# The last layer's scores, down projections and last projection from rounded high and low parts

### What is the reference?

```python
xn = _layernorm(x, axis=-1)
x = x + _L1_attn_ref(xn, ...) + _L1_ffn_ref(xn, ...)
# attention to 32 fixed patterns, 16 heads
A = sparsemax(scale * einsum('blhe,bshe->bhls', xn @ Wq + bq, keys))
out = einsum('bhls,bshd->blhd', A, values).transpose(0, 2, 1, 3).reshape(B, L, H * D) @ Wo + bo
# eight experts, selected rows only, and a shared MLP of two halves
y = silu(x @ gw.T) * (x @ uw.T) @ dw.T
out = out + where(sel[:, None], y * wmean, 0)
```

### What was edited?

The hidden rows, the rows for the scores, the down weights (before, float32), the score weights, the rows of the last projection and its weights are each cut into a rounded high part and a low part (the rest), and multiplied in three terms: high by high, high by low, low by high. In the last layer ScalarE writes the high parts and GpSimd subtracts the low parts; VectorE no longer makes the low part of the chunk's rows. The sort's last stage and the running sum are recast, with the sum over pairs. The experts' mean weights are applied in the hidden multiplication and no more to the down weights. The weights pass through HBM from the attention stage and are cut in mixing, whose steps are reordered. In finish ScalarE writes the high part and VectorE the low part of the turned rows.

```diff
             def scores(c, t):
...
-                for k in range(EC):
-                    ins = pe.matmul(pZ[:], xT_score[:, k, t, :], s["to_scores"][:, k, :],
-                                    start=(k == 0), stop=(k == EC - 1))
+                steps = [(a, b, k) for a, b in TERMS for k in range(EC)]
+                for a, b, k in steps:
+                    ins = pe.matmul(pZ[:], xT_score[a][:, k, t, :], s[f"to_scores{b}"][:, k, :],
+                                    start=(a, b, k) == steps[0], stop=(a, b, k) == steps[-1])
...
             def down(c, i):
-                pe.wait_ge(h_ready, MLPS * c + i + 1)
+                pe.wait_ge(h_high, MLPS * c + i + 1)
...
                 for t in range(TPC):
-                    ins = pe.matmul(pD[t // 2][:, t % 2, :], h[i % 2][:, t * P:(t + 1) * P], s["down"][:, ORDER[i], :],
-                                    start=False,
+                    for b in range(2):
+                        pe.matmul(pD[t // 2][:, t % 2, :], h_parts[i % 2][0][:, t * P:(t + 1) * P],
+                                  s[f"down{b}"][:, ORDER[i], :], start=False, stop=False)
+                pe.wait_ge(h_low, MLPS * c + i + 1)
+                for t in range(TPC):
+                    ins = pe.matmul(pD[t // 2][:, t % 2, :], h_parts[i % 2][1][:, t * P:(t + 1) * P],
+                                    s["down0"][:, ORDER[i], :], start=False,
                                     stop=(i == MLPS - 1 and t % 2 == 1))
...
+            def high_hidden(c, i):
+                act.wait_ge(h_ready, MLPS * c + i + 1)
+                act.copy(h_parts[i % 2][0][:], h[i % 2][:]).then_inc(h_high, 1)
...
+        @block.gpsimd
+        def _(pool):
+            def score_lows(c, k):
+                pool.wait_ge(score_cols, COLS * c + k + 1)
+                pool.tensor_tensor(score_view(1, k), score_rows(c, k), score_view(0, k).bitcast(F32),
+                                   ALU.subtract).then_inc(score_low, 1)
+            def low(c):
+                pool.wait_ge(score_cols, COLS * (c + 1))
+                wait(pool, up_made, MLPS * (c - 1))
+                pool.tensor_tensor(xp[c % 2][:, 1].rearrange("p k (t n) -> p k t n", t=2),
+                                   xT[:, 2 * c:2 * c + 2].rearrange("p t k n -> p k t n"),
+                                   xp[c % 2][:, 0].bitcast(F32).rearrange("p k (t n) -> p k t n", t=2),
+                                   ALU.subtract).then_inc(x_low, 1)
+            def low_hidden(c, i):
+                pool.wait_ge(h_high, MLPS * c + i + 1)
+                pool.tensor_tensor(h_parts[i % 2][1][:], h[i % 2][:], h_parts[i % 2][0][:].bitcast(F32),
+                                   ALU.subtract).then_inc(h_low, 1)
...
+            for c in range(NCH):
+                for i in range(MLPS):
+                    low_hidden(c, i)
+                    if c + 1 < NCH and i < EC:
+                        score_lows(c + 1, i)
+                    if c + 1 < NCH and i == LOW:
+                        low(c + 1)
...
             def threshold(c, step):
...
                 if step == 0:
-                    dve.tensor_tensor_scan(run[:], seg[:], top[:], 0.0, ALU.mult, ALU.add).then_inc(sort_step, 1)
+                    dve.tensor_tensor(tops[:, :, 0], pairs[:, :, 0], pairs[:, :, 1], ALU.add).then_inc(sort_step, 1)
                 elif step == 1:
+                    dve.tensor_tensor(smaller, pairs[:, :, 0], pairs[:, :, 1], ALU.min).then_inc(sort_step, 1)
+                elif step == 2:
+                    dve.tensor_tensor_scan(tops[:, :, 1], seg[:], tops[:, :, 0], 0.0, ALU.mult,
+                                           ALU.add).then_inc(sort_step, 1)
+                elif step == 3:
+                    dve.tensor_tensor(tops[:, :, 0], tops[:, :, 1], smaller, ALU.subtract).then_inc(sort_step, 1)
...
@@ finish
+            def low(t, u):
+                dve.wait_ge(hT_high, t + 1)
+                wait(dve, o_made, t - 1)
+                dve.tensor_tensor(hT[u][1][:], pT[u][:], hT[u][0][:].bitcast(F32), ALU.subtract).then_inc(hT_low, 1)
```

More of the change, by code:

```diff
@@ L124, in latents @@
         sin = sb("sin", [P, S])
-        x = [s["down"][:, u * TPC:(u + 1) * TPC] for u in range(2)]
+        x = [sb(f"x{u}", [P, TPC, E])[:] for u in range(2)]
         stats = sb("stats", [P, TPC, 6])
@@ L535, in attention @@
         FAR = float(1 << 20)
+        down_raw = sb("down_raw", [P, NX + SI // I1, E])
+        scores_raw = sb("scores_raw", [P, EC, H * NPAT])
         def half(i):
@@ L707, in _ @@
                     max_store(n + 1, 0, PER_A * (n + 1) + M0_SLOT + 2)
+                if n == 0:
+                    sp.wait_ge(mlp_kept, KEPT * MLPS)
+                    sp.dma_start(d["down_raw"], down_raw[:]).then_inc(pats_in, 16)
+                    sp.wait_ge(act_step, at_act["to_scores1"])
+                    sp.dma_start(d["scores_raw"], scores_raw[:]).then_inc(pats_in, 16)
+            sp.wait_ge(pats_in, 48)
             assert HPAIRS % 3 == 1
@@ L883, in mlp_copy @@
                 act.wait_ge(turned, 2 * e + 2)
-                act.copy(s["down"][:, e], pD.rearrange("p k n -> p (k n)")).then_inc(mlp_kept, 1)
+                act.copy(down_raw[:, e], pD.rearrange("p k n -> p (k n)")).then_inc(mlp_kept, 1)
             act.wait_ge(pe_step, at_pe["pats"])
@@ L904, in _ @@
                 act.wait_ge(pe_step, at_pe[f"fold{k}"])
-                st.did(act.copy(columns(s["to_scores"][:, k], E), pQ))
+                st.did(act.copy(columns(scores_raw[:, k], E), pQ))
                 mlp_copy(4 + k)
@@ L1661, in mixing @@
         consts_in = sem("consts_in")
+        raw_in = sem("raw_in")
         x_in = [sem(f"x_in{u}") for u in range(NR)]
@@ L1677, in mixing @@
         SUMS, NORM = 5, 8
+        FIRST = 3
         x_rows = d["x"].rearrange("b (t w p) e -> (b t) p w e", p=P, w=2)
@@ L1684, in wait, with weights @@
                 eng.wait_ge(sm, v)
+        def weights(a, t):
+            i = t - FIRST
+            if 0 <= i < EC:
+                return s[f"to_scores{a}"][:, i], scores_raw[:, i]
+            if EC <= i < EC + NX + SI // I1:
+                return s[f"down{a}"][:, i - EC], down_raw[:, i - EC]
+            return None
         block = ctx.enter_context(nc.Block())
@@ L1698, in _ @@
                 load(t)
+            sp.dma_start(scores_raw[:], d["scores_raw"]).then_inc(raw_in, 16)
+            sp.dma_start(down_raw[:], d["down_raw"]).then_inc(raw_in, 16)
             for t in range(STEPS):
@@ L1720, in _, with turn @@
         def _(pe):
-            def project(t):
+            def turn(t):
                 u = t % 2
@@ L1728, in project @@
                 ins.then_inc(aT_made, 1)
+            def project(t):
+                u = t % 2
                 wait(pe, sums, SUMS * (t - 2) + 1)
@@ L1758, in _ @@
             pe.wait_ge(consts_in, 32)
-            for t in range(STEPS + 2):
+            turn(0)
+            for t in range(STEPS + 3):
                 if t < STEPS:
                     project(t)
-                if t >= 2:
+                if t + 1 < STEPS:
+                    turn(t + 1)
+                if 2 <= t < STEPS + 2:
                     route(t - 2)
-                    logits(t - 2)
+                if t >= 3:
+                    logits(t - 3)
         @block.scalar
@@ L1787, in columns @@
                 act.copy(xT[:, t], pT[u][:]).then_inc(xnT_ready, 1)
+            turned(0)
             for t in range(STEPS + 2):
-                if t < STEPS:
-                    turned(t)
+                if t == FIRST:
+                    act.wait_ge(raw_in, 32)
+                if weights(0, t):
+                    act.copy(*weights(0, t))
+                if t + 1 < STEPS:
+                    turned(t + 1)
+                if t >= 2:
+                    columns(t - 2)
                 if 1 <= t <= STEPS:
                     normal(t - 1)
-                if t >= 2:
-                    columns(t - 2)
         @block.vector
@@ L1861, in _ @@
             dve.wait_ge(consts_in, 32)
-            for t in range(STEPS + 3):
+            BEHIND = 4
+            for t in range(STEPS + BEHIND):
                 if t < STEPS:
                     total(t, 0)
-                if t >= 3:
-                    choose(t - 3, 0)
+                if weights(1, t):
+                    dve.wait_ge(aT_ready, t + 2)
+                    (low, raw), (high, _) = weights(1, t), weights(0, t)
+                    dve.tensor_tensor(low, raw, high.bitcast(F32), ALU.subtract)
+                if t >= BEHIND:
+                    choose(t - BEHIND, 0)
                 if t < STEPS:
                     total(t, 1)
-                if t >= 3:
-                    choose(t - 3, 1)
+                if t >= BEHIND:
+                    choose(t - BEHIND, 1)
                 if t < STEPS:
                     total(t, 2)
-                if t >= 3:
-                    choose(t - 3, 2)
+                if t >= BEHIND:
+                    choose(t - BEHIND, 2)
```

(136 more changed lines are left out.)

43 lines of the change are left out of this document (20 added, 23 removed).

### What does the profiler show before the change?

How to read it: one execution, slowest core, us unless ns; L and a number is a source line. 1 busy time by engine, 2 the same in 40 slices (tenths; PEclk the granted TensorE clock), 3 DMA queues, 4 the chain that set the end, 5 groups by cost and what they waited for, 6 DMA issues and landing times. The chain is left out here.

```text
span 2151.5 us, 35048 instructions
## 1 busy us (share of the span) xinstructions
PE 1975.7 (92%) x11857; PEld 1195.0 (56%) x11874; DVE 1539.6 (72%) x3465; ACT 1036.2 (48%) x2246; POOL 514.7 (24%) x932
## 2 busy tenths in 40 slices
PE   7869999999999999999889999995779999999998
PEld 3333233333333333333289999994546777777776
DVE  6879888788888778888145333323569999999993
ACT  3436667666766667777744444442331222221112
POOL 4654123322222222222223333335500000000000
PEclk9989999999999999999989999996789999999999
DMA  5555111111111111110123222215420000000005
GB/s 193 188 170 214 44 39 57 56 39 33 35 37 37 43 43 43 43 43 11 50 76 116 90 89 88 89 40 150 140 74 1 20 20 20 20 20 20 1 10 171
DMA packets 111781, 143.69 MB, mean 67 GB/s; under 512 B 12153, under 2 KB 96769, under 8 KB 111233
## 3 DMA queue, kind: packets, MB, share of 16 engines
q1 hardware_dynamic: 87248, 98.09, 14.2%
q0 software_dynamic: 10400, 31.47, 4.3%
q10 hardware_dynamic: 13968, 12.06, 1.7%
HBM read 85.10 MB, written 56.10 MB: 66 GB/s over the span
## 5 line engine op out<-in xcount | busy, mean ns | idle before, releaser
L854 ACT ACTIVATE at_wt<-at_B 128x512 f32<-128x512 f32 (+3 forms) x1280 | 607.4, 538 | 269.6 <-PE at_B L953 255.3
L1259 DVE TENSOR_REDUCE at_piece_max<-at_A 128x1 f32<-128x512 f32 x768 | 488.3, 683 | 75.7 <-PE at_A L934 71.7
L971 PE MATMUL at_O<-at_wt,at_v 128*32 128x512 f32 (+3 forms) x2560 | 318.0, 549 | 0.0
L754 POOL TENSOR_SCALAR_AFFINE_SELECT at_wt<-at_wt 128x128 f32<-128x128 f32 x512 | 147.8, 294 | 644.5 <-ACT at_wt L854 635.7
L1256 DVE CUSTOM_DVE_ANT_0 at_junk<-at_A,s_hide 128x128 bf16<-128x128 f32 (+3 forms) x512 | 230.5, 487 | 73.2 <-PE at_A L934 72.6
L1474 PE MATMUL ex_H<-ex_xT,ex_w_in 128*128 128x256 f32 x1920 | 248.0, 286 | 4.0 <-DVE ex_xT L1581 4.0
L1474 PEld LDWEIGHTS ex_H<-ex_xT,ex_w_in 128*128 128x128 f32 x1920 | 237.2, 193 | 4.4 <-DVE ex_w_out L1586 4.4
L1595 DVE TENSOR_TENSOR ex_h<-ex_act_a,ex_H 128x256 f32<-128x256 f32 x160 | 66.9, 418 | 212.9 <-ACT ex_act_a L1523 212.8
L2160 ACT ACTIVATE l_act_g<-l_G 128x512 f32<-128x512 f32 x80 | 47.9, 599 | 298.9 <-PE l_G L2074 241.3
L934 PE MATMUL at_A<-s_k,s_q 96*128 96x512 bf16 (+2 forms) x480 | 165.2, 361 | 25.2 <-PEq L104 9.6
L1516 POOL TENSOR_TENSOR ex_hT<-ex_h,ex_hT 128x256 fp32r<-128x256 f32 x160 | 123.2, 775 | 254.5 <-ACT ex_hT L1527 254.5
(11 more groups left out here) (271 smaller groups left out, 2787.2 us busy)
## 6 DMA issues: line engine op xcount, KB each, us to landing
buf<-at_room POOLq DMA_DIRECT2D x10, 1024.0 KB, 9.1
s_first_rows<-buf SPq DMA_DIRECT2D x40, 256.0 KB, 2.7
expert_out<-ex_y ACTq DMA_DIRECT2D x40, 256.0 KB, 2.1
s_raw_in<-in_W_in SPq DMA_DIRECT2D x8, 1024.0 KB
q_parts<-parts SPq DMA_DIRECT2D x16, 384.0 KB, 3.5
s_down<-in_x SPq DMA_DIRECT2D x8, 512.0 KB, 4.7
xn<-s_raw_in SPq DMA_DIRECT2D x8, 512.0 KB, 5.5
at_v<-v SPq DMA_DIRECT2D x16, 256.0 KB, 2.9
```

The source lines that it names most:

```text
L754: pool.affine_select(block_, block_, [[1, P]], ALU.is_ge, 0.0, base=0, channel_multiplier=-1).then_inc(hidden, 1)
L854: act.activation(wt[(HP * p + h) % NE_][:, q0:CH], pB_of(p, h, u)[:, q0:CH], ACT.Exp, scale=D ** -0.5).then_inc(wt_ready, 1)
L971: pe.matmul(pO[j % 2][rows, q0:CH], vs[n % 3][:, kt // TPC, kt % TPC, :], wt[(HP * p + h) % NE_][:, q0:CH], start=kt < 2 and not late, sto ...
L1259: ins = dve.tensor_reduce(top, pA[slot % NA][:, 0:w], AX.X, ALU.max)
```

### How long did it take before?

| | |
|---|---|
| median of three runs | 2156.13 us |
| profiled execution: its own time, its span | 2153.26 us, 2151.5 us |
| TensorE (PE) busy | 1975.7 us, 92% |
| VectorE (DVE) busy | 1539.6 us, 72% |
| ScalarE (ACT) busy | 1036.2 us, 48% |
| GpSimd (POOL) busy | 514.7 us, 24% |
| mean granted TensorE clock | 0.962 |

### What was expected?

VectorE was to become the bound: 54 us plus 14 or 15 from GpSimd, about 68.5 us a chunk. Eight chunks cost about 53 us, mixing and last projection may give back 3: 2206 us, between 2145 and 2235.

### Faster or slower?

New time over old: 1.0463, so slower.

The changed kernel takes 2257.46 us (median of ten runs, 2251.42 to 2262.48) against 2156.41 us before, a ratio of 1.0463 with the interval 1.044 to 1.0485: slower by about 101 us, outside the predicted range.

What follows compares the result with a forecast made beforehand.

Steps and rivals of the forecast that it cites:

- The main cause it named: Last layer: GpSimd's subtractions, reading SBUF twice, exclude VectorE's sorts, so most of GpSimd's 16 us a chunk adds to VectorE's.
- 54 plus 14 or 15 is about 68.5 us, and VectorE becomes the bound: Last layer, per chunk: VectorE's own work of about 54 us plus 14 or 15 us of GpSimd's time.
- the down projection: Last layer: twelve matmuls at about 1.43 us replace eight float32 at 1.95; at most 0.5 us, ten times a chunk.
- A set of scores: Last layer, TensorE: the scores give about 1 us more, beside the down projection's gain.
- 57 or 58 had been forecast: Last layer: TensorE's work falls to some 57 or 58 us a chunk, from 61.9 us a chunk before.
- The other side, GpSimd fitting beside VectorE: Last layer: subtractions fit beside VectorE's PSUM reads and waits; TensorE sets about 59 us a chunk, near 2130 us; faster 0.17.
- GpSimd's time: Last layer: subtractions of ten times 512 columns, twice 512 and once 1024 take 16 us a chunk, 1.15 us per 512.
- give back 3 us: Outside the chunks: the mixing stage and the last projection may give back 3 us.

### Why was the prediction wrong?

**The main cause it named was the right one.** It said that GpSimd's subtractions would hold up VectorE's sorts, since both read two operands from SBUF, and that VectorE would then set the pace. In the changed kernel sorts that took 1.22 us take 2.3 where GpSimd subtracts beside them; with the division behind them that is some 13 us in each of the eight chunks of 512 tokens. With GpSimd writing zeros at the same places, busy nearly as long (86 of 300 us against 101), but reading nothing, every sort took 1.21 to 1.24 us again, a chunk 61.2 us in place of 75.4, and the kernel 2137.0 us, where the kernel before took 2148.27 on the same chip. With subtractions whose results nobody uses added to the kernel before, it took 2197.4 us there. So GpSimd's reads of SBUF beside VectorE's two-operand instructions are the cause of the slower time. The Trainium skill says the same in SBUF — State Buffer, section Who interferes with whom: a VectorE instruction with two SBUF inputs contends with a GpSimd instruction that reads SBUF, not with one that only writes it. The traces agree on both halves, 2.31 us beside a subtraction and 1.24 at most beside fills.

**The step that failed is the sum: "54 plus 14 or 15 is about 68.5 us, and VectorE becomes the bound".** VectorE's work came out about as forecast, 69.1 us a chunk, though in part by luck: its own work was 55.9 us where GpSimd read nothing, not 54, and the hold-ups added 13, not 14 or 15. The chunk took 75.4, because VectorE also waited 6.3 us in each, and the sum gave it none. The trace of before had the warning: VectorE was busy 317.73 of 345 us of the stage, so it waited some 5 us a chunk of 61.9 already, 3 of them at the chunk's end for the first up product (engine, line, releaser: us in total, times, longest):

```profile
DVE l_h L2241 <- PE l_U L2079: 19.0, 6, 3.2
```

While TensorE, busy 339.55 of these 345 us, set the pace, these waits could cost little; once VectorE set it, they counted in full, and grew. They come from the order of the two engines over the single bank of scores: VectorE emptied it at the end of its list, TensorE stood in order ahead of the next scores for up to 5.3 us, and VectorE then had to wait for scores and up products. With nothing changed but that VectorE copies the scores out behind its first sort step, it was busy 298.62 of 300 us, a chunk took 68.1 us and the kernel 2194.94 us, 1.022 times the kernel before where the changed kernel took 1.0463 times. Of the 7.3 us that this took off a chunk some 6 are waits, the rest shorter hold-ups. As 1.022 times 2156.41 is 2204, the forecast of 2206 us was that of a kernel in which VectorE never waits.

**TensorE's clock made the waits dearer.** In the changed kernel TensorE was busy 0.89 of the 6 us from 1808 us, and the granted clock of the next 6 was 0.76, in the mean between its two levels of 1.2 and 2.4 GHz (busy us and instructions of PE, PEld, DVE, ACT and POOL, granted clock, DMA):

```profile
1808.00:1814.00 6.00, 0.89 (x4) 0.41 (x3) 5.96 (x6) 0.54 (x2) 1.53 (x1) 0.96 0.00 0
1814.00:1820.00 6.00, 6.00 (x29) 4.96 (x30) 3.57 (x5) 0.65 (x2) 1.28 (x1) 0.76 0.00 0
1820.00:1826.00 6.00, 6.00 (x36) 4.95 (x36) 5.97 (x4) 1.30 (x3) 1.56 (x1) 1.00 0.01 3
```

Six score matmuls behind the wait took 2.93 us, the next six, at a granted clock of 1.00, took 1.56:

```profile
1813.78 2.93 PE L2076 MATMUL l_Z<-s_to_scores,l_xT_score 128*128 128x512 f32 x6 [5.11 <-DVE l_z L2278]
...
1821.23 1.56 PE L2076 MATMUL l_Z<-s_to_scores,l_xT_score 128*128 128x512 f32 x6
```

VectorE waited 2.37 us for the slow six, so an estimated 1.4 us of that wait are the clock's, the difference of the two times. Over the stage the granted clock fell from 1.00 to 0.93, and with the scores copied early it was 0.99. How much of the 6.3 us is the clock's alone was not measured. The Trainium skill tells of it in TensorE: Matmul & The Clock Gate, section HAM oscillation — how this bites in real kernels: once TensorE has waited long enough it is throttled again, and the work behind the wait starts at the lower clock; this trace agrees, with the rows above.

**TensorE gained less from the down projection than the prediction set.** For the down product of one MLP it set 1.43 us for twelve matmuls from rounded parts against 1.95 for eight in float32 (four in the program, which the trace shows as eight). The twelve came out as set; the eight had never cost 1.95, since the record of the last one reaches into the next group. From start to start, in the kernel before:

```profile
1782.01 1.89 PE L2095 MATMUL l_D<-s_down,l_h 128*128 128x256 f32 x8
1783.55 1.75 PE L2069 MATMUL l_G<-l_xp,s_gate_up 128*128 128x512 f32 x6
```

and after:

```profile
1822.62 1.12 PE L2137 MATMUL l_D<-s_down,l_h_part 128*128 128x256 f32 x8
1823.58 0.64 PE L2141 MATMUL l_D<-s_down,l_h_part 128*128 128x256 f32 x4
1824.05 1.56 PE L2113 MATMUL l_G<-l_xp,s_gate_up 128*128 128x512 f32 x6
```

That is 1.54 and 1.43 us, 0.1 us each and about 1 us a chunk, not up to 5. A set of scores went from 1.71 to 1.39 us, about 1 us a chunk, as set. In sum TensorE came from 60.9 us of busy time a chunk (339.55 / 345 x 61.9) to 58.2 in the kernel whose GpSimd reads nothing; 57 or 58 had been forecast, counted down from 61.9, the whole period of a chunk. That came out nearly right by two misses that offset each other, a start 1 us too high and a gain put too large.

**The other side, GpSimd fitting beside VectorE, was priced about right.** It was put at 59 us a chunk and 2130 us; with GpSimd reading nothing it came to 61.2 us and 2137.0, which is 0.9949 times the kernel before, or 2145 us where that takes 2156.41. TensorE did not set that pace alone: it was busy 58.2 us of the 61.2, and VectorE still waited 5.3.

**GpSimd's time was underrated and its effect was not.** 16 us a chunk were forecast, 25 are in the trace, in part as it waits for running sorts itself: a subtraction released during a sort took 1.56 us, the same one 1.28 while VectorE waited. What it cost VectorE was 13 us where 14 or 15 were forecast.

**Two further points.** With VectorE making all low parts, 13 instructions more a chunk, the kernel took 2197.37 us, 1.0226 times the kernel before in place of 1.0463: for a hidden product 0.69 us of VectorE's own work replaced 1.09 us of standing still, and VectorE was busy 63.8 us a chunk in place of 69.1. The prediction had the mixing stage and the last projection give back 3 us: from the experts' first matmul to the first chunk the time fell by 6.8 us, and the last projection took 2.2 more.

### What carries over to other kernels?

Before work is moved to an idle GpSimd, look at which VectorE instructions run at that moment: where both read two tiles from SBUF, the work is not moved but added, here at 1.1 us for a subtraction that VectorE makes in 0.69. When a change makes a second engine the bound, its new period is its work plus its waits, and the waits that cost little under the old bound are to be read from the trace and added. A bank that two in-order engines hand to each other is best emptied as soon as it is full; here that took 7.3 us off a chunk of 75.4.

### What did the runs show of the hardware that was not expected?

- GpSimd gets in between sorts issued back to back: released during one sort, it waits for the end of that one and holds up the next for 1.06 to 1.11 us. With a subtraction of 512 columns added behind each hidden product of the kernel before, 56 of 80 held up a sort, each time the second behind the hidden product; no first, third or fourth one took over 1.23 us.
- The reduction to the thresholds, with one SBUF operand, took 2285 or 2286 ns in the same run, though in all eight chunks a subtraction was still going on when it began. The division, with two, kept its 2284 ns there, as it had begun before the subtraction; in the changed kernel, where the subtraction came first, it took 3264.
- Twelve matmuls of 256 columns from rounded parts took 1.43 us from start to start, the float32 product, four matmuls that the trace shows as eight, 1.54: three terms in place of float32 save little at this size.
